# New engine orders for the image-pair loop, and two output buffers in place of four for the experts

## The chip, the core and the metric

The kernel runs on one core of a Trainium2 chip. The metric is the device time of one execution in microseconds (us). Five engines work side by side and meet only through semaphores: PE (TensorE, matmuls into PSUM), DVE (VectorE), ACT (ScalarE), POOL (GpSimd) and SP (SyncE, which here only issues DMAs). Each takes its instructions strictly in its own order, so an instruction that waits holds up all that stand behind it on that engine.

## What is computed

64 images of 196 patches are embedded, 128 text rows join each, a selective scan (state space block) with 16 states for each of 192 channels is added, then a mixture of experts with a shared expert. All is float32. Cut to what matters:

```python
h = concatenate([patch_embedding(x), txt], axis=1)               # 64 x 324 x 192
n = layernorm(h)
Bm, Cm = split(n @ W_bc.T + b_bc)                                # 16 each
delta = softplus((n @ W_1.T) @ W_d.T + b_d)
state = exp(delta * A) * state + delta * Bm * n                  # over the 324 rows of an image
h = h + einsum('bdn,bn->bd', state, Cm)                          # y
n = layernorm(h)
topk, w = top6(sigmoid(n @ Wg.T) + e_bias)                       # of 128 experts, at most 192 rows each
routed[rows of e] += w * ((silu(n @ Wg_e) * (n @ Wu_e)) @ Wd_e)  # for each expert e
h = h + routed + (silu(n @ Wsg) * (n @ Wsu)) @ Wsd               # shared expert, 928 wide
```

## The kernel before, in words

**Stage one** (phase1) takes the images in 32 pairs. Body i of the loop works on several pairs at once: a piece (kind, lag, k) in the dict ORDER treats pair i - lag. Bodies -2 to 2 and 29 to 34 are written out and leave out the pieces of pairs that don't exist; bodies 3 to 28 are a hardware loop of 13 rounds with two bodies in each. ORDER holds for each engine the order of its pieces in a body, written out by hand; it's the whole schedule. The kinds:

- emb_a, emb, emb_stats, emb_scale: patch embedding, its square sums by PE (x_sq is ACT's), its statistics by DVE and ACT, and the scaled rows. Lag -2 and -1.
- ln1 pieces, x1_turn, bc_values, step, softplus: layer norm, transposes, the values B, C and delta of the next pair. Lag -1. The softplus ends on POOL with a memset (L497) that releases du_ready.
- decay (ACT, three exponentials into PSUM), fill_b (POOL, the input of state k), scan (DVE, the recurrence, L662), fill_c (DVE multiplies state k by C, L668, and POOL adds it to y, L507): the 16 states of pair i, lag 0. Decay k waits for fill_c k - 2 of the body, since there are two PSUM buffers; fill_b k waits for the sum k - 4.
- resid, ln2 pieces, x2_turn, gate: lag 1. choose, weigh, count, up_g, up_u: top six experts, their counts, and the shared expert in 8 columns of 116; lag 2. down_a and down: its second product, three row groups, lag 3.
- up_g k: PE waits for DVE's product k - 1, since gate and up share their PSUM banks; ACT loads the silu table and applies it (ag); up_u k: PE waits for ag; DVE multiplies (inter, L754). to_exp loads the other table again.
- warm: PE multiplies the identity by weights, twice, for its clock's sake only.

PSUM has one bank for work (resid, turns, gate, count, bc_values, step, find, warm) and one for sums (down, emb). PE may start a piece in such a bank only when the piece before it in the same bank has been copied out, by ACT in nearly all cases. SP issues the loads of the B and C rows in groups of four states (load_b, load_c), and load_x, load_txt and the stores.

The function pieces filters ORDER for body i. For body -1 it also moves the embedding pieces of lag -2 behind all others.

**Stage two** (phase2) runs over 128 experts with lags in the same way (EXPERT_ORDER). POOL gathers the rows of an expert with two indirect DMAs (token, L1027) into xg, a ring of RING = 4. PE transposes them (turn) and multiplies (up, down), DVE finds the tokens of later experts and writes yo, weighted output rows (L1117), and POOL adds them to the output in memory by two accumulating indirect DMAs (scatter, L1036). The scatter of expert n starts only when that of n - 1 has landed. DVE in body i takes down, up, up, weigh, token, one_hot, dot. SP loads each expert's weights three experts ahead. yo and scatter_idx have four buffers, and DVE writes one when the scatter of four experts before has landed (semaphores added).

## Time and profile before

| | |
|---|---|
| median of 3 runs | 4382.68 us (4380.31 to 4403.4) |
| the profiled execution | 4380.31 us, its span 4378.6 us |
| busy in the span | PE 88%, DVE 75%, ACT 60%, POOL 69% |
| mean granted PE clock | 0.953 of full speed |
| memory traffic | 404.99 MB read, 64.56 MB written |

Busy is the share of the span in which an engine executes. Shares over the whole span mix two stages with different limits, so the stages are read apart. A wait in brackets behind a row is the idle time of that engine just before it, and what ended it. Matmuls overlap, so PE's busy time counts their tails.

### The profile page before, as it was taken

The page shows a single profiled execution, that of the slowest core. Times are in us where ns is not written, and L with a number is a line of the kernel's source. Part 1 is how long each engine was busy: PE and PEld are TensorE (multiplying, and loading weights), DVE is VectorE, ACT ScalarE, POOL GpSimd, SP SyncE. Part 2 cuts the span into 40 slices and gives each one's busy share as a digit, 9 for nine tenths or more (in the row PEclk, how much of TensorE's full clock was granted, in tenths as well). Part 3 has the DMA queues.
Part 4 walks back from the last instruction along what each step waited for, and adds up shares of the span by engine and source line. Part 5 has one row for each costly group of instructions (what it writes and reads, how often), then busy time and mean ns, then how long its engine had stood idle before and what let it go on. Part 6 is the DMA issues. An engine that isn't in the chain of part 4 may idle for free. (4 is left out here: it accounts for less than half of the span.)

```text
span 4378.6 us, 74439 instructions
## 1 busy us (share of the span) xinstructions
...
## 2 busy tenths in 40 slices
...
GB/s 81 86 84 81 104 79 91 97 82 98 84 93 95 82 95 88 91 97 82 93 89 91 97 82 90 81 82 36 16 182 185 169 174 175 177 168 179 176 184 111
DMA packets 243533, 473.54 MB, mean 108 GB/s; under 512 B 39644, under 2 KB 162080, under 8 KB 243220
## 3 DMA queue, kind: packets, MB, share of 16 engines
...
q14 instruction: 156, 1.28, 0.1%
HBM read 404.99 MB, written 64.56 MB: 107 GB/s over the span
## 5 line engine op out<-in xcount | busy, mean ns | idle before, releaser
L507 POOL TENSOR_TENSOR y<-y,state 128x972 f32<-128x972 f32 x448 | 1015.9, 2268 | 341.3 <-DVE state L668 332.9
L486 POOL TENSOR_TENSOR state<-du,b_rows 128x972 f32<-128x972 f32 x512 | 1187.8, 2333 | 3.0
L662 DVE TENSOR_TENSOR_SCAN ps<-ps,state 128x972 f32<-128x972 f32 x512 | 1113.6, 2181 | 61.4 <-ACT ps L530 47.8
L530 ACT ACTIVATE ps<-delta,a_neg 128x324 f32<-128x324 f32 x1536 | 727.2, 521 | 309.5 <-DVE state L668 249.7
L1036 POOL DMA_INDIRECT out_rows<-yo,scatter_idx x256 | 370.0, 1445 | 469.0 <-DMA out_rows<-yo,scatter_idx 391.4
L668 DVE TENSOR_TENSOR state<-ps,c_rows 128x972 f32<-128x972 f32 x512 | 597.8, 1168 | 35.3 <-DVE ps L662 0.5
L782 PE MATMUL ps<-ws_d,inter 116*98 116x192 f32 (+1 forms) x3072 | 535.6, 328 | 16.6 <-issue 10.6
L782 PEld LDWEIGHTS ps<-ws_d,inter 116*98 116x98 f32 (+1 forms) x3072 | 498.0, 174 | 24.5 <-issue 15.7
L754 DVE TENSOR_TENSOR inter<-ag,ps 116x648 f32<-116x648 f32 x256 | 211.5, 826 | 314.5 <-PE ps L767 314.4
L1167 PE MATMUL e_ps<-w_down,e_inter 116*96 116x192 f32 x2048 | 402.6, 356 | 0.7 <-DVE yo L1117 0.7
L764 PE MATMUL ps<-x2f,ws_u 128*116 128x324 f32 x1024 | 344.2, 460 | 49.5 <-ACT ag L638 47.6
L1098 DVE TENSOR_TENSOR e_inter<-e_ag,e_ps 116x384 f32<-116x384 f32 x256 | 141.9, 554 | 309.3 <-ACT e_ag L1062 283.6
L1167 PEld LDWEIGHTS e_ps<-w_down,e_inter 116*96 116x96 f32 x2048 | 358.6, 181 | 11.6 <-issue 1.3
L764 PE MATMUL ps<-x2f,ws_g 128*116 128x324 f32 x1024 | 335.5, 450 | 27.6 <-DVE inter L754 22.2
L1062 ACT ACTIVATE e_ag<-e_ps 116x384 f32<-116x384 f32 x256 | 125.8, 491 | 377.8 <-PE e_ps L1159 366.7
L640 ACT ACT_TABLE_LOAD x256 | 328.4, 1283 | 7.3
L635 ACT ACT_TABLE_LOAD x256 | 328.4, 1283 | 4.5
L1027 POOL DMA_INDIRECT xg<-token_rows,gather_idx x256 | 249.4, 974 | 106.1 <-issue 85.4
L850 PE MATMUL ps<-w_tok,x_in 128*98 128x194 f32 x1536 | 296.1, 344 | 0.0
L764 PEld LDWEIGHTS ps<-x2f,ws_u 128*116 128x116 f32 x1024 | 168.8, 182 | 154.4 <-ACT ag L638 89.3
L1153 PE MATMUL e_ps<-xgt,w_lo 128*116 128x192 f32 x1024 | 254.9, 331 | 1.9 <-ACT xgt L1052 1.9
L850 PEld LDWEIGHTS ps<-w_tok,x_in 128*98 128x98 f32 x1536 | 254.0, 173 | 3.2
...
## 6 DMA issues: line engine op xcount, KB each, us to landing
b_rows<-bc_rows SPq DMA_DIRECT2D x256, 324.0 KB, 5.0
c_rows<-bc_rows SPq DMA_DIRECT2D x256, 324.0 KB, 5.6
w_lo<-in_we_up SPq DMA_DIRECT2D x128, 348.0 KB
w_down<-in_we_down SPq DMA_DIRECT2D x128, 348.0 KB
...
w_hi<-in_we_up SPq DMA_DIRECT2D x256, 116.0 KB
image_cnt<-running_counts SPq DMA_DIRECT2D x256, 81.0 KB
w_lo<-in_we_up SPq DMA_DIRECT2D x128, 116.0 KB
```

The lines of the kernel that those rows point to most:

```text
L486: nc.gpsimd.tensor_tensor(b.state[n % 4][:], b.du[t.p][:], row, ALU.mult).then_inc(input_ready, 1)
L507: nc.gpsimd.tensor_tensor(y, y, b.state[n % 4][:], ALU.add).then_inc(y_added, 1)
L530: ins = nc.scalar.activation(to[:, c * L:c * L + L], b.delta[t.p][:, c, :], ACT.Exp, scale=b.a_neg[:, c, k:k + 1])
L635: nc.scalar.preload_act_table_set(SILU_SET)
L640: nc.scalar.preload_act_table_set(EXP_SET)
L662: nc.vector.tensor_tensor_scan(s, s, b.state[k % 4][:].rearrange("p a t -> p (a t)"), 0.0, ALU.mult, ALU.add).then_inc(scan_done, 1)
L668: nc.vector.tensor_tensor(b.state[k % 4][:], state_ps[k % 2].rearrange("p (a t) -> p a t", a=3), row, ALU.mult).then_inc(c_used, 1)
L764: nc.tensor.matmul(gu_ps[:, q], weights[:, 0, cols], b.x2f[t.p][:, q, :], start=True, stop=False)
L782: mm = nc.tensor.matmul(sums[0:ROWS[k], D * q:D * q + D], b.inter[:, j, q, OFF[k]:OFF[k] + ROWS[k]], b.ws_d[:, j, :], start=(j == 0), stop ...
L850: mm = nc.tensor.matmul(sums[0:98, 196 * c:196 * c + D + 2], b.x_in[:, k, f, at], b.w_tok[:, f, :], start=(f == 0), stop=(f == PC - 1))
L1036: nc.gpsimd.indirect_dma_start(out, bass.IndirectOffsetOnAxis(ap=scatter_idx[t.q][:, q:q + 1], axis=0), yo[t.q][:, q, :], None, compute_op ...
L1167: mm = nc.tensor.matmul(down_ps[:, D * q:D * q + D], inter[t.p][:, f // 2, f % 2, HALF * q:HALF * q + HALF], w_down[t.q][:, f, :], start=( ...
```

## The change

Stage one gets another ORDER for each engine. In the loop each engine still executes the same pieces as often, with these exceptions in lag: decay 0 and fill_b 0 of a pair go to the end of the body before (lag -1), and ACT's part of emb_stats has lag -2 in place of -1. The eight warms stand at other places. pieces no longer moves anything in body -1. In stage two POOL takes the scatter first and gathers with lag -4 in place of -3. yo, scatter_idx and the semaphores added become pairs, indexed by t.p, and the counts waited for follow (pair_uses). The diff, cut to pe, act and sp in full, the beginning of dve and the ends of pool:

```diff
     "pe": (
-        ("down_a", 3, 0), ("down", 3, 0), ("resid", 1, 0), ("down_a", 3, 1), ("down", 3, 1), ("resid", 1, 1), ("down_a", 3, 2), ("down", 3, 2),
-        ("up_g", 2, 0), ("resid", 1, 2), ("up_u", 2, 0), ("emb_a", -2, 0), ("count", 2, 0), ("up_g", 2, 1), ("count", 2, 1), ("emb", -2, 0), ("up_u", 2, 1),
-        ("warm", 2, 1), ("up_g", 2, 2), ("x2_turn", 1, 0), ("find", 2, 0), ("emb_a", -2, 1), ("up_u", 2, 2), ("warm", 2, 2), ("emb", -2, 1),
-        ("x2_turn", 1, 1), ("up_g", 2, 3), ("x2_turn", 1, 2), ("up_u", 2, 3), ("warm", 2, 3), ("x1_turn", -1, 0), ("up_g", 2, 4), ("x1_turn", -1, 1),
-        ("x1_turn", -1, 2), ("up_u", 2, 4), ("bc_values", -1, 0), ("up_g", 2, 5), ("gate", 1, 0), ("warm", 2, 4), ("gate", 1, 1), ("step", -1, 0),
-        ("up_u", 2, 5), ("step", -1, 1), ("up_g", 2, 6), ("warm", 2, 5), ("step", -1, 2), ("up_u", 2, 6), ("warm", 2, 6), ("up_g", 2, 7), ("warm", 2, 7),
-        ("up_u", 2, 7), ("warm", 1, 0)
+        ("down_a", 3, 0), ("down", 3, 0), ("down_a", 3, 1), ("resid", 1, 0), ("down", 3, 1), ("resid", 1, 1), ("down_a", 3, 2), ("down", 3, 2),
+        ("up_g", 2, 0), ("resid", 1, 2), ("up_u", 2, 0), ("count", 2, 0), ("warm", 2, 0), ("count", 2, 1), ("emb_a", -2, 0), ("find", 2, 0), ("up_g", 2, 1),
+        ("emb", -2, 0), ("up_u", 2, 1), ("warm", 2, 1), ("warm", 2, 2), ("x2_turn", 1, 0), ("up_g", 2, 2), ("emb_a", -2, 1), ("up_u", 2, 2), ("emb", -2, 1),
+        ("x2_turn", 1, 1), ("up_g", 2, 3), ("x2_turn", 1, 2), ("up_u", 2, 3), ("warm", 2, 3), ("up_g", 2, 4), ("x1_turn", -1, 0), ("x1_turn", -1, 1),
+        ("up_u", 2, 4), ("warm", 2, 4), ("x1_turn", -1, 2), ("bc_values", -1, 0), ("up_g", 2, 5), ("gate", 1, 0), ("gate", 1, 1), ("up_u", 2, 5),
+        ("warm", 2, 5), ("step", -1, 0), ("step", -1, 1), ("up_g", 2, 6), ("warm", 2, 6), ("step", -1, 2), ("up_u", 2, 6), ("up_g", 2, 7), ("warm", 2, 7),
+        ("up_u", 2, 7)
     ),
     "act": (
-        ("decay", 0, 0), ("decay", 0, 1), ("down", 3, 0), ("decay", 0, 2), ("emb_a", -2, 0), ("resid", 1, 0), ("down", 3, 1), ("decay", 0, 3),
-        ("emb_stats", -1, 0), ("decay", 0, 4), ("resid", 1, 1), ("down", 3, 2), ("up_g", 2, 0), ("decay", 0, 5), ("resid", 1, 2), ("decay", 0, 6),
-        ("to_exp", 2, 0), ("count", 2, 0), ("ln2_stats", 1, 0), ("up_g", 2, 1), ("count", 2, 1), ("to_exp", 2, 1), ("emb_a", -2, 1), ("emb", -2, 0),
-        ("ln2_apply", 1, 0), ("decay", 0, 7), ("ln1_stats", -1, 0), ("up_g", 2, 2), ("to_exp", 2, 2), ("x2_turn", 1, 0), ("ln1_apply", -1, 0),
-        ("decay", 0, 8), ("decay", 0, 9), ("x2_turn", 1, 1), ("up_g", 2, 3), ("x2_turn", 1, 2), ("emb", -2, 1), ("to_exp", 2, 3), ("decay", 0, 10),
-        ("x1_turn", -1, 0), ("up_g", 2, 4), ("x1_turn", -1, 1), ("to_exp", 2, 4), ("x1_turn", -1, 2), ("decay", 0, 11), ("decay", 0, 12),
-        ("bc_values", -1, 0), ("up_g", 2, 5), ("gate", 1, 0), ("decay", 0, 13), ("gate", 1, 1), ("to_exp", 2, 5), ("step", -1, 0), ("decay", 0, 14),
-        ("decay", 0, 15), ("step", -1, 1), ("up_g", 2, 6), ("to_exp", 2, 6), ("step", -1, 2), ("softplus", -1, 0), ("up_g", 2, 7), ("to_exp", 2, 7)
+        ("down", 3, 0), ("decay", 0, 1), ("decay", 0, 2), ("resid", 1, 0), ("down", 3, 1), ("decay", 0, 3), ("decay", 0, 4), ("resid", 1, 1), ("down", 3, 2),
+        ("up_g", 2, 0), ("to_exp", 2, 0), ("resid", 1, 2), ("decay", 0, 5), ("count", 2, 0), ("emb_a", -2, 0), ("count", 2, 1), ("ln2_stats", 1, 0),
+        ("decay", 0, 6), ("up_g", 2, 1), ("emb_a", -2, 1), ("to_exp", 2, 1), ("ln2_apply", 1, 0), ("decay", 0, 7), ("ln1_stats", -1, 0), ("emb", -2, 0),
+        ("up_g", 2, 2), ("x2_turn", 1, 0), ("to_exp", 2, 2), ("decay", 0, 8), ("ln1_apply", -1, 0), ("decay", 0, 9), ("x2_turn", 1, 1), ("up_g", 2, 3),
+        ("to_exp", 2, 3), ("x2_turn", 1, 2), ("decay", 0, 10), ("up_g", 2, 4), ("x1_turn", -1, 0), ("to_exp", 2, 4), ("emb", -2, 1), ("x1_turn", -1, 1),
+        ("decay", 0, 11), ("decay", 0, 12), ("x1_turn", -1, 2), ("bc_values", -1, 0), ("emb_stats", -2, 0), ("up_g", 2, 5), ("gate", 1, 0), ("to_exp", 2, 5),
+        ("gate", 1, 1), ("decay", 0, 13), ("step", -1, 0), ("decay", 0, 14), ("step", -1, 1), ("up_g", 2, 6), ("to_exp", 2, 6), ("step", -1, 2),
+        ("softplus", -1, 0), ("decay", 0, 15), ("up_g", 2, 7), ("to_exp", 2, 7), ("decay", -1, 0)
     ),
     "dve": (
-        ("choose", 2, 0), ("choose", 2, 1), ("choose", 2, 2), ("scan", 0, 0), ("fill_c", 0, 0), ("scan", 0, 1), ("fill_c", 0, 1), ("scan", 0, 2),
-        ("weigh", 2, 0), ("fill_c", 0, 2), ("scan", 0, 3), ("scan", 0, 4), ("fill_c", 0, 3), ("weigh", 2, 1), ("fill_c", 0, 4), ("up_u", 2, 0),
-        ("ln2_stats", 1, 0), ("scan", 0, 5), ("find_a", 2, 0), ("ln2_apply", 1, 0), ("emb_scale", -1, 0), ("fill_c", 0, 5), ("up_u", 2, 1),
-        ("ln1_stats", -1, 0), ("find", 2, 0), ("scan", 0, 6), ("ln1_apply", -1, 0), ("fill_c", 0, 6), ("scan", 0, 7), ("fill_c", 0, 7), ("up_u", 2, 2),
...
+        ("choose", 2, 0), ("choose", 2, 1), ("choose", 2, 2), ("scan", 0, 0), ("scan", 0, 1), ("fill_c", 0, 0), ("fill_c", 0, 1), ("scan", 0, 2),
+        ("weigh", 2, 0), ("fill_c", 0, 2), ("scan", 0, 3), ("fill_c", 0, 3), ("scan", 0, 4), ("weigh", 2, 1), ("find_a", 2, 0), ("fill_c", 0, 4),
+        ("scan", 0, 5), ("ln2_stats", 1, 0), ("up_u", 2, 0), ("emb_scale", -1, 0), ("find", 2, 0), ("fill_c", 0, 5), ("scan", 0, 6), ("ln2_apply", 1, 0),
+        ("up_u", 2, 1), ("ln1_stats", -1, 0), ("fill_c", 0, 6), ("ln1_apply", -1, 0), ("scan", 0, 7), ("fill_c", 0, 7), ("scan", 0, 8), ("up_u", 2, 2),
...
     ),
     "pool": (
-        ("fill_c", 0, 0), ("fill_b", 0, 0), ("fill_b", 0, 1), ("fill_b", 0, 2), ("fill_b", 0, 3), ("fill_c", 0, 1), ("fill_b", 0, 4), ("fill_c", 0, 2),
...
-        ("softplus", -1, 0), ("fill_c", 0, 15)
+        ("fill_b", 0, 1), ("fill_b", 0, 2), ("fill_b", 0, 3), ("fill_c", 0, 0), ("fill_c", 0, 1), ("fill_b", 0, 4), ("fill_c", 0, 2), ("fill_b", 0, 5),
...
+        ("fill_c", 0, 11), ("fill_b", 0, 14), ("fill_c", 0, 12), ("fill_b", 0, 15), ("fill_c", 0, 13), ("fill_c", 0, 14), ("softplus", -1, 0),
+        ("fill_b", -1, 0), ("fill_c", 0, 15)
     ),
     "sp": (
-        ("load_b", 0, 1), ("load_x", -2, 0), ("store_out", 3, 0), ("store_out", 3, 1), ("load_c", 0, 1), ("load_b", 0, 2), ("store_out", 3, 2),
-        ("load_txt", -1, 0), ("store_mid", 2, 0), ("load_b", 0, 3), ("load_c", 0, 2), ("load_c", 0, 3), ("bc_values", -1, 0), ("load_b", -1, 0),
-        ("load_c", -1, 0)
+        ("load_x", -2, 0), ("store_out", 3, 0), ("load_b", 0, 1), ("store_out", 3, 1), ("load_c", 0, 1), ("store_out", 3, 2), ("store_mid", 2, 0),
+        ("load_txt", -1, 0), ("load_b", 0, 2), ("load_b", 0, 3), ("load_c", 0, 2), ("load_c", 0, 3), ("bc_values", -1, 0), ("load_c", -1, 0),
+        ("load_b", -1, 0)
     ),
...
 def pieces(engine, i):
-    todo = [x for x in SCHEDULE[engine] if (PAIRS - 1 if x[0] in ("find_a", "find") else 0) <= i - x[1] < PAIRS]
-    return sorted(todo, key=lambda x: x[1] == -2 and x[0][:3] == "emb") if i == FIRST_BODY + 1 else todo
+    return [x for x in SCHEDULE[engine] if (PAIRS - 1 if x[0] in ("find_a", "find") else 0) <= i - x[1] < PAIRS]
...
+    def pair_uses(self):
+
+        return 2 * self.h + self.q // 2
+
 EXPERT_ORDER = {
     "sp": (("load_find", -7), ("load_up", -3), ("load_down", -3)),
-    "pool": (("token", -3), ("scatter", 2)),
+    "pool": (("scatter", 2), ("token", -4)),
     "act": (("dot", 0), ("up", 0, 0), ("up", 0, 1), ("turn", -1)),
...
-    gather_idx, scatter_idx = (ring(RING, name, [HALF, 2], U32) for name in ("gather_idx", "scatter_idx"))
+    gather_idx, scatter_idx = ring(RING, "gather_idx", [HALF, 2], U32), ring(2, "scatter_idx", [HALF, 2], U32)
...
-    yo = ring(RING, "yo", [HALF, 2, D])
+    yo = ring(2, "yo", [HALF, 2, D])
...
-    added = [sem(f"added{p}") for p in range(RING)]
+    added = [sem(f"added{p}") for p in range(2)]
...
                         pool.wait_ge(yo_ready, t.v + 1)
                         before = t.plus(-1)
-                        wait(pool, added[before.q], 32 * before.h + 32)
+                        wait(pool, added[before.p], 32 * before.pair_uses() + 32)
                         pool.sem_inc(waited, 1)
                         for q in range(2):
-                            nc.gpsimd.indirect_dma_start(out, bass.IndirectOffsetOnAxis(ap=scatter_idx[t.q][:, q:q + 1], axis=0), yo[t.q][:, q, :], None, compute_op=ALU.add).then_inc(added[t.q], 16)
+                            nc.gpsimd.indirect_dma_start(out, bass.IndirectOffsetOnAxis(ap=scatter_idx[t.p][:, q:q + 1], axis=0), yo[t.p][:, q, :], None, compute_op=ALU.add).then_inc(added[t.p], 16)
-            for p in range(RING):
-                pool.wait_ge(added[p], 32 * E // RING)
+            for p in range(2):
+                pool.wait_ge(added[p], 32 * E // 2)
...
                     elif kind == "down":
                         dve.wait_ge(down_full, t.v + 1)
                         dve.wait_ge(weight_ready, t.v + 1)
-                        wait(dve, added[t.q], 32 * t.h)
-                        nc.vector.tensor_tensor(yo[t.q][:], down_ps.rearrange("p (q d) -> p q d", q=2),
+                        wait(dve, added[t.p], 32 * t.pair_uses())
+                        nc.vector.tensor_tensor(yo[t.p][:], down_ps.rearrange("p (q d) -> p q d", q=2),
-                        nc.vector.tensor_copy(scatter_idx[t.q][:], tokens[:, :, bass.ds(t.v, 1)].rearrange("p q o -> p (q o)")).then_inc(scatter_ready, 1)
+                        nc.vector.tensor_copy(scatter_idx[t.p][:], tokens[:, :, bass.ds(t.v, 1)].rearrange("p q o -> p (q o)")).then_inc(scatter_ready, 1)
```

## Rows read from the trace of the kernel before

**Rows 1.** Windows of the whole core: start and end, us, busy us of each engine (instructions), clock, DMA, GB/s.

```profile
2106.47:2195.74 89.27, 85.16 (x467) 60.73 (x466) 78.63 (x111) 73.94 (x128) 75.18 (x35) 1.00 0.35 92
369.01:2744.33 2375.32, 2232.46 (x12118) 1586.56 (x12117) 2074.71 (x2887) 1923.27 (x3302) 1953.06 (x885) 0.99 0.34 90
3222.08:4370.00 1147.92, 1028.62 (x7032) 925.95 (x7028) 675.24 (x1848) 256.83 (x752) 606.95 (x500) 0.94 0.72 172
```

**Rows 2.** Timeline of POOL, line L497: start us, duration us, engine, line, operation, wait before.

```profile
369.01 0.10 POOL L497 MEMSET delta<- 128x3 f32 x1 [0.15 <-POOL du L494]
...
2106.18 0.10 POOL L497 MEMSET delta<- 128x3 f32 x1 [0.15 <-POOL du L494]
...
2195.44 0.10 POOL L497 MEMSET delta<- 128x3 f32 x1 [0.15 <-POOL du L494]
...
2744.33 0.10 POOL L497 MEMSET delta<- 128x3 f32 x1 [0.15 <-POOL du L494]
```

**Rows 3.** Timeline of DVE, line L717, in two neighbouring bodies.

```profile
2106.34 0.95 DVE L717 SCALAR_TENSOR_TENSOR ch<-gt,e_bias 128x768 f32<-128x768 f32 x1
...
2197.91 2.99 DVE L717 SCALAR_TENSOR_TENSOR ch<-gt,e_bias 128x768 f32<-128x768 f32 x1 [2.24 <-issue]
```

**Rows 4.** Timeline of PE in the body that starts at 2106.47 us.

```profile
2166.53 0.50 PE L806 MATMUL ps<-ident,xn 98*128 98x98 f32 x3 [0.71 <-ACT xf L599]
...
2174.89 0.81 PE L833 MATMUL ps<-w_tok,ident 128*128 128x324 f32 x2 [0.73 <-ACT gt L633]
...
2178.40 0.81 PE L862 MATMUL ps<-bcv,wd 32*128 32x324 f32 x2 [0.64 <-ACT gt L633]
...
2194.73 0.81 PE L833 MATMUL ps<-w_tok,ident 128*128 128x324 f32 x2
```

**Rows 5.** Timeline of POOL, line L1036, the first scatter of an expert's two.

```profile
3222.08 1.49 POOL L1036 DMA_INDIRECT out_rows<-yo,scatter_idx  x1 [2.37 <-DVE scatter_idx L1119]
...
4157.06 1.46 POOL L1036 DMA_INDIRECT out_rows<-yo,scatter_idx  x1 [3.28 <-DMA out_rows<-yo,scatter_idx]
...
4287.20 1.45 POOL L1036 DMA_INDIRECT out_rows<-yo,scatter_idx  x1 [2.62 <-DMA out_rows<-yo,scatter_idx]
...
4368.06 1.41 POOL L1036 DMA_INDIRECT out_rows<-yo,scatter_idx  x1 [2.75 <-DMA out_rows<-yo,scatter_idx]
```

**Rows 6.** Waits of the whole span: engine, line, waited for: us in total, times, longest us.

```profile
POOL out_rows L1036 <- DMA out_rows<-yo,scatter_idx: 391.4, 116, 5.1
```

**Rows 7.** Lines view: group xcount | busy us, mean ns of one | idle before, releaser.

```profile
L635 ACT ACT_TABLE_LOAD x256 | 328.4, 1283 | 4.5
L638 ACT ACTIVATE ag<-ps 116x648 f32<-116x648 f32 x256 | 182.1, 711 | 49.9 <-PE ps L767 45.4
L552 ACT ACTIVATE h<-ps 98x384 f32<-98x384 f32 (+1 forms) x96 | 47.0, 489 | 234.8 <-PE ps L784 234.8
L618 ACT ACTIVATE soft<-ps,bd 128x324 f32<-128x324 f32 x96 | 50.2, 523 | 0.0
L625 ACT ACTIVATE soft<-soft 128x972 f32<-128x972 f32 x32 | 32.4, 1013 | 3.7
L662 DVE TENSOR_TENSOR_SCAN ps<-ps,state 128x972 f32<-128x972 f32 x512 | 1113.6, 2181 | 61.4 <-ACT ps L530 47.8 <-POOL state L486 13.6
L754 DVE TENSOR_TENSOR inter<-ag,ps 116x648 f32<-116x648 f32 x256 | 211.5, 826 | 314.5 <-PE ps L767 314.4
```

**Rows 8.** Timeline of POOL and of ACT around the first pair's scan.

```profile
106.00 0.10 POOL L497 MEMSET delta<- 128x3 f32 x1 [0.15 <-POOL du L494]
...
118.97 1.43 ACT L530 ACTIVATE ps<-delta,a_neg 128x324 f32<-128x324 f32 x3
```

**Rows 9.** Timeline of PE in stage two, after a gather's wait and without one.

```profile
3423.31 0.42 PE L1141 MATMUL e_ps<-ident,xg 96*128 96x96 f32 x1 [3.50 <-DMA xg<-token_rows,gather_idx]
...
3424.01 5.33 PE L1167 MATMUL e_ps<-w_down,e_inter 116*96 116x192 f32 x16
...
3702.22 2.77 PE L1167 MATMUL e_ps<-w_down,e_inter 116*96 116x192 f32 x16
```

More of the change, by code:

```diff
@@ L83 @@
-        ("weigh", 2, 0), ("fill_c", 0, 2), ("scan", 0, 3), ("scan", 0, 4), ("fill_c", 0, 3), ("weigh", 2, 1), ("fill_c", 0, 4), ("up_u", 2, 0),
-        ("ln2_stats", 1, 0), ("scan", 0, 5), ("find_a", 2, 0), ("ln2_apply", 1, 0), ("emb_scale", -1, 0), ("fill_c", 0, 5), ("up_u", 2, 1),
-        ("ln1_stats", -1, 0), ("find", 2, 0), ("scan", 0, 6), ("ln1_apply", -1, 0), ("fill_c", 0, 6), ("scan", 0, 7), ("fill_c", 0, 7), ("up_u", 2, 2),
-        ("scan", 0, 8), ("fill_c", 0, 8), ("scan", 0, 9), ("up_u", 2, 3), ("fill_c", 0, 9), ("scan", 0, 10), ("fill_c", 0, 10), ("up_u", 2, 4),
@@ L87 @@
-        ("scan", 0, 11), ("fill_c", 0, 11), ("scan", 0, 12), ("fill_c", 0, 12), ("scan", 0, 13), ("fill_c", 0, 13), ("up_u", 2, 5), ("scan", 0, 14),
-        ("fill_c", 0, 14), ("up_u", 2, 6), ("emb_stats", -2, 0), ("scan", 0, 15), ("fill_c", 0, 15), ("up_u", 2, 7)
+        ("choose", 2, 0), ("choose", 2, 1), ("choose", 2, 2), ("scan", 0, 0), ("scan", 0, 1), ("fill_c", 0, 0), ("fill_c", 0, 1), ("scan", 0, 2),
+        ("weigh", 2, 0), ("fill_c", 0, 2), ("scan", 0, 3), ("fill_c", 0, 3), ("scan", 0, 4), ("weigh", 2, 1), ("find_a", 2, 0), ("fill_c", 0, 4),
@@ new lines @@
+        ("scan", 0, 5), ("ln2_stats", 1, 0), ("up_u", 2, 0), ("emb_scale", -1, 0), ("find", 2, 0), ("fill_c", 0, 5), ("scan", 0, 6), ("ln2_apply", 1, 0),
+        ("up_u", 2, 1), ("ln1_stats", -1, 0), ("fill_c", 0, 6), ("ln1_apply", -1, 0), ("scan", 0, 7), ("fill_c", 0, 7), ("scan", 0, 8), ("up_u", 2, 2),
+        ("fill_c", 0, 8), ("scan", 0, 9), ("up_u", 2, 3), ("fill_c", 0, 9), ("scan", 0, 10), ("fill_c", 0, 10), ("up_u", 2, 4), ("scan", 0, 11),
+        ("emb_stats", -2, 0), ("scan", 0, 12), ("fill_c", 0, 11), ("fill_c", 0, 12), ("up_u", 2, 5), ("scan", 0, 13), ("fill_c", 0, 13), ("scan", 0, 14),
```

6 lines of the change are left out of this document (3 added, 3 removed).

## The prediction

> **What bounds the kernel now.** First the windows by stage [rows 1]: from 369 to 2744 us the loop over image pairs runs, PE busy 94% of the time at a granted clock of 0.99 (2.4 GHz), DVE 87%, ACT 81%, POOL 82%. From 3222 us the experts run, PE busy 90%, POOL 53%. One engine sets neither end alone, so the order of waits has to be read.
>
> Stage one, by POOL's memset that ends each pair's softplus (row L497), once per body [rows 2]: 26 bodies take 2744.33 - 369.01 = 2375.3 us, 91.36 each, but they alternate: 89.26 in the one that is shown, so about 93.5 in its neighbours. The program repeats two bodies, and the long one holds the jump back: DVE stands 2.24 us with nothing to wait for and its first operation takes 2.99 us where it takes 0.95 in the other body [rows 3]. These 4.3 us return as 4.4 us of period. In the short body PE is the pacer: busy 85.16 of 89.27 us [rows 1]. Counted from the start of one piece to the start of the next, which leaves out the overlapping tails that the view calls busy, its pieces take 84.1 us and its pauses 5.2. The largest pauses are at the one work bank in PSUM [rows 4]: 0.73 us after the first gate, 0.64 after the second, 0.71 between two x1 turns. Elsewhere the order puts other work between a matmul group and the copy that frees its bank: a resid between down 0 and the next down_a, a warm (two dummy matmuls, about 0.95 us) between up_u 7 and down_a [rows 4].
>
> Stage two, by POOL's scatters: 127 intervals from 3222.08 to 4368.06 us, 9.02 us each [rows 5]. POOL waits 391 us in 116 of them for the scatter before to land, at most 5.1 us at a time [rows 6], beside 5.7 us of its own for two scatters and two gathers with their gaps; PE's busy 1028.6 us are 8.0 an expert [rows 1], and it waits up to 3.5 us for a gather [rows 9]. So the chain scatter, landing, next scatter is the bound. An interval goes up to 5.7 + 5.1 = 10.8 us, and 15 in a row from 4157.06 to 4287.20 average 8.68. Beside SP's issues in the same timeline, the long ones see two bursts of expert weights, the short ones a single one.
>
> **The change, part by part.** (1) The orders of stage one. Each engine executes the same pieces in the loop, eight warms too, so no work goes; what changes is who stands behind whom. I walk one short body with durations of before: a decay is three exponentials, 1.43 us [rows 8]; a table load 1.28; silu 0.71; a down copy 0.49; softplus 2 x 1.01; a step two copies of 0.52, together 0.95; scan 2.18; up_u on DVE 0.83 [rows 7]. A copy starts about 0.2 us after PE passes on from its matmul group, and PE resumes 0.06 us after the copy: with gate's copies of 0.56 that makes the 0.8 between the groups, nearly all of the 0.73 listed [rows 4]. With DVE's last up_u as zero, PE now pauses at:
> - down_a 1, directly behind down 0 in the same bank: 0.2 + 0.49 + 0.06 = 0.75 us (resid 0 stood between).
> - warm 0 behind count 0: ACT finishes resid 2 at 26.0 and decay 5 at 27.5, copies count 0 until 28.0; PE came at 27.05: 1.0.
> - up_g 1: PE comes at 33.0, but DVE now runs scan 5 and the layer norm statistics ahead of up_u 0 and gives inter 0 at 33.97: 1.0.
> - x1_turn 1 directly behind x1_turn 0 (up_g 4 stood between), whose copy is behind silu 4: 0.86.
> - bc_values: the copy of x1_turn 2 is now behind decays 11 and 12, 2 x 1.43 us: 1.5.
> - gate 1 directly behind gate 0 (a warm stood between): 1.1.
> - step 1 directly behind step 0 (up_u 5 stood between): its copies take 0.95 us, in all 1.2.
> - up_g 7 directly behind up_u 6 (a warm stood between): 0.1 + 0.83 + 0.06 = 1.0 for DVE's product.
> - up_u 7: behind step 2 ACT has softplus (2.1), decay 15 (1.43), a load and silu; ag comes at 93.5, PE at 91.9: 1.7.
> - down_a 0 directly behind up_u 7 (the last warm stood between): 1.0.
>
> Together 11.1, and 1.2 for turns and steps that now follow a warm in the same bank at 0.23 each: 12.3 for 5.2, +7.1 us, a short body of 96.4. In the long body DVE's 4.3 us again delay scan 0 and so inter 0; they give back the 0.5 us that scan 1 waits in the walk: 100.2 for 93.7. Mean +6.9. Over 26 bodies that is 179 us, over bodies 2, 29 and 30, which carry nearly the same pieces, 21, and 3 for body 31: **+203**. Below: if each pause that the walk charges to ACT's or DVE's queue (5.2 us) vanishes and only the six adjacent ones stay, +1.9 a body, +55 in all. Above: DVE and POOL have 10 and 14 us idle in a body [rows 1] and can't become the bound, so +9 a body, +260.
>
> Decay 0 and fill_b 0 moved to the end of the body before: fill_b 0 (2.3 us) now precedes the last fill_c, and both lie beside DVE's choose (5.6 us), which scan 0 awaits in any case; nothing gained, and the y sum reaches resid at 3 us, needed at 9.7. POOL's 75 busy us [rows 1] leave room. SP: load_b 1 and load_c 1 go past store_out 0 and 1, which wait for PE's downs; c lands at some 22 us for a use at 27, b at 13 for 15: hidden by 2 us; without that cover a fill_b waits, up to 2 us. load_txt, load_b 2 and 3 stand behind store_mid and land 7 us or more ahead.
>
> (2) The start. Without the sort in pieces, the embedding of pair 1 (four groups, some 16 us with its copies) precedes pair 0's turns. Before, the same work stood behind them and held decay 0 until 118.97 although the softplus was done at 106.00 [rows 8]. The delay changes place: x1_turn 0 comes 13 us later and decay 0 directly after its softplus, at about 119. Value 0, from -3 to +5 us.
>
> (3) Stage two, POOL's order. A gather with lag -4 behind the scatter is the same endless sequence as lag -3 ahead of it: scatter of i - 2, gather of i + 4. Cost 0. That the gather starts earlier would be the mistake here.
>
> (4) yo and its indices in two buffers. DVE's down of expert n waits for the landing of scatter n - 2, not n - 4. DVE queues up, weigh, token, one_hot and dot behind it, and PE's next down waits for yo. Before, DVE was up to two experts ahead; now it is released when scatter n - 1 starts, one interval early enough for scatter n. From that release PE's next down can start after at most 8.0 + 0.7 us for yo, against an interval of 9.02: PE doesn't bound it. What may move is the phase of the weights' bursts against the scatter. I expect one burst in each interval, near the landing: 9.15, +16 us; bounds 8.68 (-43) and, with the long kind every second time, 9.5 (+60). The last scatters of before ran from a backlog, with a wait of 2.75 us behind 3.1 of their own [rows 5]; now three or so come at PE's 8.0: +6.
>
> PE's clock: after a pause of 3.5 us for a gather the next matmuls of 192 columns ran at the lower level, sixteen of them in 5.33 us, not 2.77 [rows 9]. No pause of the walk is over 1.7 us, and stage one kept 0.99 with pauses to 0.73 and, at the jump, 1.8. I leave the clock as it is. "TensorE: Matmul & The Clock Gate" of the Trainium skill, in Part 1, tells of a second way to lose it, many small pauses between groups that send the gate to and fro; by that rule the result would be the clock rival below, and the 0.99 of stage one so far speaks against it.
>
> Sum against the profiled execution of 4380.3 us (span 4378.6; the median of three runs is 4382.7): 203 + 0 + 0 + 16 + 6 = 225, **about 4605 us**.
>
> **Rivals.**
> - Half the pauses. ACT's or DVE's queue runs ahead of my walk and covers them, +3 a body: 90 + 20, 4490 us. For it: each pause rests on a few tenths. Against: six are two neighbours in one bank or one product, which no queue covers.
> - The clock gives way in stage one. At the 0.94 that stage two has [rows 1], PE's 85.2 us become 5.4 us longer, a further +160: 4765. For it: the pauses double. Against: none is long.
> - Two yo buffers starve the scatter, intervals near 10.4: +170 in stage two, 4770. It needs PE cold every time.
> - The other side: the jump is hidden. The new order gives DVE idle time, and if the 4.3 us of the long body fall into it they are gone: -4.4 in 13 bodies, -57 us, and 4325 if new pauses don't eat it. It decides below +2.2 us a body of pauses. Against: inter 0 is late already in the walk, right after the jump.
> - The change does nothing: orders so alike that pauses only move, phase two bound by the same chain: 4385.
>
> **How the numbers follow.** Forecast 0.66, half 0.14, clock 0.04, starved scatter 0.04, hidden jump 0.07, nothing 0.05. This kernel can be told from no change at about 0.5%, 22 us: slower 0.88, same 0.05, faster 0.07. The range, 4440 to 4700, takes in the half case and the upper bounds of stage one; the likeliest's own is 4540 to 4670.
>
> **What the profile after would show.** Memsets 96 and 100 us apart, or 98 each; PE busy near 88% in the loop; pauses of about 1 us at step 1, gate 1, bc_values, up_g 7 and down_a 0; clock still 0.99; scan 0 first at about 120 us; the experts' first scatter some 200 us later, its intervals between 8.7 and 9.5 and more even, PE's waits for gathers gone and DVE's for a landing in their place. Wrong if the bodies take under 93 us, or if stage two moves by over 60.

## The result: 377 us slower, and the profile after

The changed kernel takes **4759.75 us** (median of three, 4747.87 to 4792.27) where the kernel before takes 4382.68: ratio 1.0861, 95% interval 1.0764 to 1.096. The forecast was 4605, range 4440 to 4700. The sign is right, the size is not: +377 us for +222. Where runs of one kernel differ by more than 1.5%, those within 1.5% of the fastest are compared.

The profiled execution (4760.4 us) splits at the same marks as the one before. First the windows of the whole core: one body of the loop, a slow body, the loop, the experts; columns as in [rows 1].

```profile
2588.61:2690.59 101.98, 87.89 (x468) 61.30 (x470) 86.00 (x112) 72.59 (x126) 74.47 (x34) 0.98 0.30 81
...
1016.92:1125.37 108.45, 94.49 (x468) 64.32 (x470) 84.68 (x112) 72.72 (x126) 74.44 (x34) 0.92 0.27 76
...
395.27:3099.99 2704.72, 2330.27 (x12118) 1618.93 (x12120) 2226.91 (x2887) 1888.30 (x3276) 1936.47 (x884) 0.97 0.30 79
...
3616.35:4750.00 1133.65, 1024.36 (x7032) 915.91 (x7028) 665.21 (x1848) 256.40 (x752) 602.99 (x499) 0.96 0.74 175
```

Then the timeline of POOL: the memsets that answer to [rows 2] and the first and last scatter, for [rows 5].

```profile
118.57 0.10 POOL L496 MEMSET delta<- 128x3 f32 x1 [0.16 <-POOL du L493]
...
395.27 0.10 POOL L496 MEMSET delta<- 128x3 f32 x1 [0.15 <-POOL du L493]
...
3616.35 1.49 POOL L1039 DMA_INDIRECT out_rows<-yo,scatter_idx  x1 [2.37 <-DVE scatter_idx L1122]
...
4748.46 1.40 POOL L1039 DMA_INDIRECT out_rows<-yo,scatter_idx  x1 [2.73 <-DMA out_rows<-yo,scatter_idx]
```

Up to the loop +26.3 us (395.27 for 369.01), the loop +329.4 (2704.7 for 2375.3, 104.0 a body for 91.4), the last bodies +38.6, the scatters -13.9 (1132.1 for 1146.0): +380.4. To the first scatter that is +394 where the forecast had +203.

The window of the loop names the suspect: DVE executes the same 2887 instructions in 2226.9 us, not 2074.7, 5.9 us a body more. Its groups in the loop, first before, then after (group xcount | busy us, mean ns | idle before):

```profile
L735 DVE SCALAR_TENSOR_TENSOR ch<-gt,mask 128x768 f32<-128x768 f32 x26 | 30.6, 1178 | 0.0
L652 DVE SCALAR_TENSOR_TENSOR stat<-stat 128x6 f32<-128x6 f32 (+1 forms) x78 | 12.9, 165 | 2.7
L651 DVE SCALAR_TENSOR_TENSOR stat<-stat 128x6 f32<-128x6 f32 (+1 forms) x78 | 12.8, 165 | 2.7
L650 DVE TENSOR_TENSOR stat<-stat 128x6 f32<-128x6 f32 (+1 forms) x78 | 12.0, 153 | 0.0
```

```profile
L661 DVE TENSOR_TENSOR_SCAN ps<-ps,state 128x972 f32<-128x972 f32 x416 | 906.2, 2183 | 75.9 <-ACT ps L529 75.6
...
L649 DVE TENSOR_TENSOR stat<-stat 128x6 f32<-128x6 f32 (+1 forms) x78 | 80.2, 1028 | 4.3 <-ACT stat L517 4.2
L734 DVE SCALAR_TENSOR_TENSOR ch<-gt,mask 128x768 f32<-128x768 f32 x26 | 77.9, 2995 | 0.0
L651 DVE SCALAR_TENSOR_TENSOR stat<-stat 128x6 f32<-128x6 f32 (+1 forms) x78 | 64.6, 829 | 2.7
L650 DVE SCALAR_TENSOR_TENSOR stat<-stat 128x6 f32<-128x6 f32 (+1 forms) x78 | 50.9, 653 | 2.7
```

The three operations of a Newton step (of the reciprocal square roots) work on six columns or four and take four to seven times their time on average; L734 is weigh 0. The scans, which read PSUM and SBUF, keep their time (2183 ns, before 2180). The timelines of DVE, POOL and PE in the body that starts at 2588.61 show how:

```profile
2633.99 1.17 DVE L667 TENSOR_TENSOR state<-ps,c_rows 128x972 f32<-128x972 f32 x1
2635.42 2.16 DVE L649 TENSOR_TENSOR stat<-stat 128x6 f32<-128x6 f32 x1 [0.26 <-ACT stat L517]
2637.62 2.16 DVE L650 SCALAR_TENSOR_TENSOR stat<-stat 128x6 f32<-128x6 f32 x1
2639.81 2.16 DVE L651 SCALAR_TENSOR_TENSOR stat<-stat 128x6 f32<-128x6 f32 x1
2642.01 0.17 DVE L710 SCALAR_TENSOR_TENSOR stat<-mean_var,stat 128x6 f32<-128x6 f32 x1
...
2635.32 2.24 POOL L506 TENSOR_TENSOR y<-y,state 128x972 f32<-128x972 f32 x1 [5.12 <-DVE state L667]
2637.52 4.43 POOL L485 TENSOR_TENSOR state<-du,b_rows 128x972 f32<-128x972 f32 x2
...
2648.51 1.76 PE L763 MATMUL ps<-x2f,ws_g 128*116 128x324 f32 x4 [3.90 <-DVE inter L753]
```

fill_c 6 (L667) wakes POOL for three operations in a row. The three DVE operations of the Newton step, whose inputs are all in SBUF, then end at 2637.58, 2639.78 and 2641.97 us, where POOL's sum ends at 2637.56 and its two fillings, 4.43 us together, at 2641.95. What is 0.5 us alone takes 6.6; scan 7, fill_c 7, scan 8 and up_u 2 stand behind it, and PE waits 3.90 us for inter 2 (the product of up_u 2) before up_g 3 (the expectations below call it up_g 4, one too far). The Trainium skill, "SBUF — State Buffer", section "SBUF: two separate sides", has the rule: DVE and GpSimd share a pair of SBUF ports as an exclusive lock, held for a whole instruction, which a DVE operation with two SBUF inputs needs against a GpSimd operation that reads SBUF. The trace agrees: 2.16 us for each operation beside POOL's, 0.17 for L710 at 2642.01 when POOL is done.

The other pauses of PE in this body, for [rows 4]:

```profile
2590.23 2.84 PE L781 MATMUL ps<-ws_d,inter 116*98 116x192 f32 x16 [0.93 <-DVE inter L753]
2596.91 2.84 PE L781 MATMUL ps<-ws_d,inter 116*98 116x192 f32 x16 [0.58 <-ACT h L551]
2618.37 0.81 PE L832 MATMUL ps<-w_tok,ident 128*128 128x324 f32 x2 [0.95 <-ACT cnt L567]
2633.83 0.47 PE L807 MATMUL ps<-ident,x 98*128 98x98 f32 x3 [1.13 <-ACT x L592]
2659.06 0.50 PE L805 MATMUL ps<-ident,xn 98*128 98x98 f32 x3 [0.71 <-ACT xf L598]
2664.24 1.88 PE L855 MATMUL ps<-xf,wbc 128*96 128x324 f32 x6 [1.29 <-ACT xf L598]
2670.52 0.90 PE L816 MATMUL ps<-wg,x2f 128*98 128x128 f32 x6 [0.91 <-ACT gt L632]
2677.19 0.81 PE L861 MATMUL ps<-bcv,wd 32*128 32x324 f32 x2 [1.04 <-ACT soft L617]
2684.84 1.35 PE L763 MATMUL ps<-x2f,ws_g 128*116 128x324 f32 x4 [0.93 <-DVE inter L753]
2689.21 1.35 PE L763 MATMUL ps<-x2f,ws_u 128*116 128x324 f32 x4 [1.26 <-ACT ag L637]
```

Nine of the ten that the forecast named are there within 0.5 us: down_a 0 and 1, count 0, x1_turn 1, bc_values, gate 1, step 1, up_g 7, up_u 7. up_g 1 doesn't wait. Two are there that it did not name, 1.13 us at x2_turn 0 and the 3.90.

In stage two the waits of the whole span (for [rows 6]) have changed as forecast: POOL's wait for a landing is shorter in total (266.9 us for 391.4), DVE waits for a landing, PE for yo, and no row of PE for a gather is left (before 104.3 us, 46 times).

```profile
DVE yo L1120 <- DMA out_rows<-yo,scatter_idx: 325.8, 113, 6.6
POOL out_rows L1039 <- DMA out_rows<-yo,scatter_idx: 266.9, 75, 5.4
...
PE e_ps L1170 <- DVE yo L1120: 98.6, 56, 4.4
```

### The profile page after: what moved, and what is told of

Read it like the earlier page. It is cut to its first block and busy times, and to the rows that moved or that the text cites. A ratio compares the mean times of both kernels' runs of the same rounds, so it can differ in the third digit from the quotient of the medians.

```text
span 4758.6 us, 74520 instructions
## 1 busy us (share of the span) xinstructions
PE 3971.8 (83%) x22114; PEld 2963.9 (62%) x22114; DVE 3441.9 (72%) x5523; ACT 2596.9 (55%) x4807; POOL 2997.6 (63%) x1609
## 3 DMA queue, kind: packets, MB, share of 16 engines
q14 instruction: 156, 1.28, 0.1%
## 5 line engine op out<-in xcount | busy, mean ns | idle before, releaser
L661 DVE TENSOR_TENSOR_SCAN ps<-ps,state 128x972 f32<-128x972 f32 x512 | 1115.2, 2183 | 131.8 <-ACT ps L529 100.6
L485 POOL TENSOR_TENSOR state<-du,b_rows 128x972 f32<-128x972 f32 x512 | 1164.1, 2290 | 10.4 <-POOL delta L496 7.1
L1039 POOL DMA_INDIRECT out_rows<-yo,scatter_idx x256 | 369.5, 1443 | 458.7 <-DMA out_rows<-yo,scatter_idx 266.9
L667 DVE TENSOR_TENSOR state<-ps,c_rows 128x972 f32<-128x972 f32 x512 | 591.0, 1164 | 22.2 <-DVE ps L661 0.5
L781 PE MATMUL ps<-ws_d,inter 116*98 116x192 f32 (+1 forms) x3072 | 549.0, 333 | 63.3 <-DVE inter L753 24.6
L763 PE MATMUL ps<-x2f,ws_g 128*116 128x324 f32 x1024 | 366.4, 484 | 170.7 <-DVE inter L753 165.9
L763 PEld LDWEIGHTS ps<-x2f,ws_g 128*116 128x116 f32 x1024 | 175.7, 189 | 292.0 <-DVE inter L753 205.2
L1060 ACT ACTIVATE tw<-logit 96x2 f32<-96x2 f32 x128 | 26.0, 203 | 582.0 <-DVE logit L1110 570.2
L1120 DVE TENSOR_TENSOR yo<-e_ps,weight 96x384 f32<-96x384 f32 x128 | 70.8, 553 | 328.3 <-DMA out_rows<-yo,scatter_idx 325.8
L637 ACT ACTIVATE ag<-ps 116x648 f32<-116x648 f32 x256 | 181.9, 710 | 187.9 <-PE ps L766 185.9
```

Of the source, the lines that this page charges most:

```text
L485: nc.gpsimd.tensor_tensor(b.state[n % 4][:], b.du[t.p][:], row, ALU.mult).then_inc(input_ready, 1)
L661: nc.vector.tensor_tensor_scan(s, s, b.state[k % 4][:].rearrange("p a t -> p (a t)"), 0.0, ALU.mult, ALU.add).then_inc(scan_done, 1)
L667: nc.vector.tensor_tensor(b.state[k % 4][:], state_ps[k % 2].rearrange("p (a t) -> p a t", a=3), row, ALU.mult).then_inc(c_used, 1)
L763: nc.tensor.matmul(gu_ps[:, q], weights[:, 0, cols], b.x2f[t.p][:, q, :], start=True, stop=False)
L781: mm = nc.tensor.matmul(sums[0:ROWS[k], D * q:D * q + D], b.inter[:, j, q, OFF[k]:OFF[k] + ROWS[k]], b.ws_d[:, j, :], start=(j == 0), stop ...
L1039: nc.gpsimd.indirect_dma_start(out, bass.IndirectOffsetOnAxis(ap=scatter_idx[t.p][:, q:q + 1], axis=0), yo[t.p][:, q, :], None, compute_op ...
```

## Experiments

Each time is a median, with its ratio to the runs of before on the same chip.

**Which stage.** Each half of the diff alone on the kernel before: all orders and `pieces`, then `EXPERT_ORDER` and the rings of two.

> The kernel before with only the orders of stage one and the order of the start taken from the changed kernel; stage two as before. Theory 1 (all of the loss is in stage one; its first scatter came 394 us later, at 3616 instead of 3222 us): 4770 to 4790 us, bodies of 102 to 106 us. Rival (the stages work on each other, as the order of the start moves work and the late stores meet the first gathers): less than 4700.

> The kernel before with only stage two taken from the changed kernel: two yo buffers, two sets of scatter indices, a gather with lag 4 behind the scatter. Theory 1 (the last scatter came 1132 us behind the first, and 1146 before): 14 us less than before, 4369 us. Rival, the forecast's term: 16 to 22 us more, 4400. A second rival: no difference, the 14 us are the luck of one execution.

Stage one alone: 4787.0 us, 1.0904 (1.0878 to 1.093), +400. Stage two alone: 4367.6, 0.9953 (0.9939 to 0.9968), -19: a small gain, clear of the spread of these runs. The two halves sum to +381 for +377 measured, so the stages are separate.

**DVE's operations beside POOL's.** First the Newton step left out of both kernels:

```
-                link(nc.vector.tensor_tensor(s[:, 0, :], s[:, 5, :], s[:, 5, :], ALU.mult))
-                link(nc.vector.scalar_tensor_tensor(s[:, 1, :], s[:, 0, :], -0.5, s[:, 4, :], ALU.mult, ALU.mult))
-                link(nc.vector.scalar_tensor_tensor(s[:, 3, :], s[:, 1, :], 1.5, s[:, 5, :], ALU.add, ALU.mult))
```

> The changed kernel without the Newton step that sharpens the reciprocal square roots of the three normalizations: DVE leaves out three operations of 128x6 or 98x4 elements in each of three chains a body (nine instructions), and ScalarE writes its own guess where their result stood. In the changed kernel's loop they take 195.7 us, 7.5 a body, where before they took 37.7, 1.5 a body; single ones last 2.16 us and end together with an operation of POOL. Theory 1 (these stretched operations are on the path and make the pause of 3.9 us ahead of up_g 4): bodies of 96 to 98 us, in all 4560 to 4620 us. Rival (the pauses come from the order of PE and ACT alone, the stretching only fills idle time of DVE): bodies of 102 and more, 4740 to 4780.

> The kernel before with the same nine small operations left out. They take 1.5 us a body there and DVE has some 10 us idle. Theory 1: 4370 to 4385 us, hardly less than before, so that what the same edit gives in the changed kernel is the stretching. Rival (the chain of dependent steps itself is on the path in either kernel): 4383 less 40 us or more.

The changed kernel falls to 4612.8 us (1.0497; 1.0448 to 1.0545), 147 less; the kernel before stays (4383.1, 0.9985; 0.9967 to 1.0004). Then one exchange of neighbours, with all work kept, in either direction:

```
 after:   - ("ln1_stats",-1,0), ("fill_c",0,6), ("ln1_apply",-1,0), ("scan",0,7)
          + ("ln1_stats",-1,0), ("ln1_apply",-1,0), ("fill_c",0,6), ("scan",0,7)
 before:  - ("scan",0,6), ("ln1_apply",-1,0), ("fill_c",0,6), ("scan",0,7)
          + ("scan",0,6), ("fill_c",0,6), ("ln1_apply",-1,0), ("scan",0,7)
```

> The changed kernel with one pair of neighbours in DVE's order exchanged: the second half of the layer norm ahead of the scan (its Newton step) goes ahead of fill_c 6 instead of behind it. No work is left out. fill_c 6 releases three operations of POOL in a row (y sum, fill_b 6, fill_b 7; 6.7 us), and the Newton step behind it ran against them at 2.16 us an operation. Theory 1 (DVE operations that read two tiles of SBUF wait for the end of POOL's operation): these run in 0.2 us again, the pause ahead of up_g 4 falls from 3.9 us to under 1, and the time falls to 4600 to 4660 us. Rival (the operations are slow for another reason, such as their place behind batch norm statistics): nothing changes, 4740 to 4780.

> The kernel before with one exchange in DVE's order: the layer norm's Newton step behind fill_c 6 instead of ahead of it, as the changed kernel has it. fill_c 6 releases two operations of POOL here (y sum and a filling, 4.5 us). Theory 1 (DVE operations of two SBUF tiles wait for POOL's operation to end): two of the three run at about 2.2 us, DVE's busy time rises by 4 us a body, and since DVE has some 10 us idle the time rises by less, 20 to 110 us. Rival (no port wait): 4375 to 4395 and DVE's busy time unchanged.

On the changed kernel the exchange gives 113 us: 4646.5 (1.0595; 1.0569 to 1.0621); DVE's busy time in the loop falls by 120.5 us. DVE's timeline there, the same step with POOL idle, and PE's, whose wait before up_g 3 is 0.34 us for 3.90:

```profile
1321.03 0.17 DVE L650 TENSOR_TENSOR stat<-stat 128x6 f32<-128x6 f32 x1 [1.33 <-ACT stat L518]
1321.23 0.17 DVE L651 SCALAR_TENSOR_TENSOR stat<-stat 128x6 f32<-128x6 f32 x1
1321.43 0.17 DVE L652 SCALAR_TENSOR_TENSOR stat<-stat 128x6 f32<-128x6 f32 x1
...
1330.56 1.35 PE L764 MATMUL ps<-x2f,ws_g 128*116 128x324 f32 x4 [0.34 <-DVE inter L754]
```

On the kernel before it costs between 130 and 221 us: its four runs took 4513, 4577, 4602 and 4604, so there is no interval. The two lower ones have their middle at 4545, +162; the median of all four, 4589.7, is the +207 that an expectation below uses. DVE's busy time in the loop rises by 132.5 us. Timelines of DVE, POOL and PE:

```profile
1514.40 0.16 DVE L650 TENSOR_TENSOR stat<-stat 128x6 f32<-128x6 f32 x1
1514.59 0.17 DVE L651 SCALAR_TENSOR_TENSOR stat<-stat 128x6 f32<-128x6 f32 x1
1514.79 2.12 DVE L652 SCALAR_TENSOR_TENSOR stat<-stat 128x6 f32<-128x6 f32 x1
1516.94 2.17 DVE L711 SCALAR_TENSOR_TENSOR stat<-mean_var,stat 128x6 f32<-128x6 f32 x1
...
1514.64 2.24 POOL L507 TENSOR_TENSOR y<-y,state 128x972 f32<-128x972 f32 x1 [3.55 <-DVE state L668]
1516.85 2.25 POOL L486 TENSOR_TENSOR state<-du,b_rows 128x972 f32<-128x972 f32 x1
...
1523.28 1.35 PE L764 MATMUL ps<-x2f,ws_g 128*116 128x324 f32 x4 [3.21 <-DVE inter L754]
```

Two operations start ahead of POOL's, two last until the ends of POOL's. The cost is above the upper end that I had expected (110 us) in each run: DVE's idle time did not absorb it. That it lies at other places of the body is my reading.

POOL's order alone from before, on the changed kernel:

> The changed kernel with POOL's order alone from before (fill_b 4 behind fill_c 1 and so on, one filling at a time rather than in pairs). Theory 1 (what counts is which DVE operations fall beside which of POOL's): the stretched operations change by some us a body and the time with them, in either direction, 4650 to 4800 us, and the sum of DVE's busy time in the loop tells the direction. Rival (POOL's order has no part in it): 4745 to 4775 and DVE's busy time unchanged at 85.6 us a body.

4742.9 us (1.082; 1.0778 to 1.0862), 17 less, which is within the spread of the runs, while DVE's busy time rises from 2227 to 2268 us. Neither theory: the sum of the stretching does not tell the time. That its place does is my reading.

**PE's six adjacent pauses.** Six pieces between neighbours, put back on three kernels with the stretching present or away, and taken out of the kernel before:

```
 ("down",3,0), + ("resid",1,0), ("down_a",3,1) ... ("x1_turn",-1,0), + ("up_g",2,4), ("x1_turn",-1,1)
 ("gate",1,0), + ("warm",2,4), ("gate",1,1), ("step",-1,0), + ("up_u",2,5), ("step",-1,1)
 ("up_u",2,6), + ("warm",2,6), ("up_g",2,7) ... ("up_u",2,7), + ("warm",2,5)
```

> The changed kernel with six pieces of PE's order put back between the neighbours that the change had brought together: resid 0 between down 0 and down_a 1, up_g 4 between x1_turn 0 and 1, a warm between gate 0 and 1, up_u 5 between step 0 and 1, a warm between up_u 6 and up_g 7, a warm behind up_u 7. The forecast charged these six pauses with 0.75 + 0.86 + 1.1 + 1.2 + 1.0 + 1.0 = 5.9 us a body. Theory 1 (the pauses add up, as the forecast has it): 5 to 6 us a body less over 29 bodies, 4590 to 4620 us. Rival (DVE's stretched operations pace the body, and time won on PE in one place is waited for in another): 4700 or more.

> The same six pieces put back in the kernel without the Newton steps (4613 us). Leaves out the same nine operations of DVE. Theory 1 (pauses and stretching are two separate terms that add): 4450 to 4480 us, 70 to 95 us above before, which is left for the other four pauses (count 0, bc_values, up_g 1, up_u 7) and the tail. Rival (they overlap, so that either cure gives what both give): 4570 to 4613.

> The changed kernel with the layer norm's Newton step ahead of fill_c 6 (4647 us) and the six pieces of PE put back. No work left out. Alone on the changed kernel the six pieces gave nothing (4756). Theory (they only count where DVE's stretched operations no longer pace the body, as in the kernel without Newton steps, where they gave 62 us): 4570 to 4600 us. Rival (the 62 us came from the Newton steps that were left out): 4630 to 4660.

> The kernel before with only the six pieces of PE's order taken out from between their neighbours, to the places that they have in the changed kernel. The forecast's price is 5.9 us a body. Theory 1 (a pause of PE is paid in full where PE is the pacer): 5 to 6 us a body, 4530 to 4560 us. Rival (as on the changed kernel, where putting the six back gave nothing, part of it is hidden by other engines): 4400 to 4500.

Out of the kernel before they cost 193 us: 4576.4 (1.0442; 1.0424 to 1.046), 6.7 us for each of 29 bodies; the forecast's price was 5.9. The granted clock of that loop is 0.97, for 0.99 before, so the price holds some of the clock's too. Back on the changed kernel they give nothing: 4756.0 (1.0827). With the Newton step left out they give 62 (4550.6, 1.0368), with it moved 49 (4597.7, 1.0479), less than expected. So a pause is paid in full on the kernel before and not on the changed one; that another ring of waits paces it there is my reading of it.

**Do the two causes add?** Both on the kernel before:

> The kernel before with both single changes: the six pieces of PE taken out from between their neighbours (alone 4576, +193) and DVE's Newton step behind fill_c 6 (alone 4590, +207). Theory 1 (PE's pauses and DVE's stretched operations cover each other in part, as on the changed kernel, where putting the six back gave nothing while the stretching was there): 4600 to 4680 us. Rival (they add): 4760 to 4800, which is the whole loss of stage one (4787).

4756.8 us (1.083; 1.0803 to 1.0857): +367, where 193 + 162 are 355 (323 to 414 with the spread of the exchange). My theory fell. The time is 3 us short of the rival's 4760 to 4800, and what the rival says holds: they add. Seven moved pieces are enough on the kernel before for nine tenths of stage one's +400. That the changed kernel loses its time in the same way is not shown: with both undone there, 213 us remain (4597.7), and the make-up differs. The windows of the loops with the six pieces out, with the exchange, and with both have a clock of 0.97, 0.96 and 0.93, where the changed kernel has 0.97; the last two rows are neighbouring bodies of the kernel with both:

```profile
373.47:2913.38 2539.91, 2297.02 (x12116) 1620.64 (x12116) 2112.49 (x2887) 1923.17 (x3302) 1953.41 (x885) 0.97 0.32 84
...
380.07:2910.20 2530.13, 2309.74 (x12116) 1613.96 (x12115) 2207.24 (x2887) 1929.78 (x3302) 1954.06 (x885) 0.96 0.32 85
...
390.11:3095.60 2705.49, 2389.80 (x12118) 1659.27 (x12116) 2221.82 (x2887) 1928.01 (x3302) 1954.26 (x884) 0.93 0.30 79
...
1117.18:1221.66 104.48, 93.64 (x466) 64.52 (x466) 85.12 (x112) 74.16 (x127) 75.16 (x34) 0.92 0.30 79
1221.66:1322.81 101.15, 88.78 (x466) 62.89 (x466) 83.86 (x112) 74.09 (x127) 75.14 (x34) 0.97 0.31 82
```

**The pauses behind ScalarE's queue.** Moved back on kernels derived from the changed one, and made on the last kernel:

```
 + ("x1_turn",-1,2), ("decay",0,11), ("decay",0,12) - ("x1_turn",-1,2)
 + ("count",2,0), ("decay",0,5) - ("count",2,0)        + ("decay",0,15), ("step",-1,1) ... - ("decay",0,15)
 dve: + ("up_u",2,0), ("scan",0,5), ("ln2_stats",1,0) - ("up_u",2,0)
```

> The kernel without the Newton steps and with the six pieces of PE put back (4551 us, bodies of 96.9 us), and now the four pauses that the forecast charged to queues are undone as well: on ScalarE count 0 ahead of decay 5, x1_turn 2 ahead of decays 11 and 12, decay 15 ahead of step 1, and on DVE up_u 0 ahead of scan 5. The forecast charged them with 1.0 + 1.5 + 1.7 + 1.0 = 5.2 us a body. Theory 1 (with the stretching away, the forecast's ten pauses are what is left): bodies of 92 to 93 us, 4400 to 4440 us. Rival (decays and scans follow each other through two banks and pace the body themselves; a piece moved ahead of a decay delays the scans behind it): 4500 to 4550 us.

> The kernel without the Newton steps and with the six pieces of PE put back (4551 us), with three of the four changes of queue order and decay 15 left where the changed kernel has it: count 0 ahead of decay 5, x1_turn 2 ahead of decays 11 and 12, up_u 0 ahead of scan 5. With decay 15 ahead of step 1 too it took 4734 us: in that trace ScalarE waits 3.6 us at decay 15 for DVE, DVE 5.1 us at up_u 5 for PE, and PE 3.6 us at step 1 for ScalarE. Theory 1 (decay 15 alone closed that ring, the other three help): 4480 to 4540 us. Rival (any piece moved ahead of a decay delays the scans): 4560 or more.

> The changed kernel with the Newton step ahead of fill_c 6 and the six pieces of PE put back (4598 us), with x1_turn 2 ahead of decays 11 and 12 on ScalarE. The largest pause of PE left is the 2.4 us at bc_values for these two decays. No work left out. Theory 1: 1.5 to 2.5 us a body less, 4530 to 4555 us. Rival (the decays then come later and the scans with them): 4590 or more.

> The same, with two more of the forecast's pauses made on ScalarE: x1_turn 2 behind decays 11 and 12 (1.5 us at bc_values) and decay 15 behind the softplus (1.7 us at up_u 7). Theory 1 (the forecast's price): 2 to 3 us a body more than the kernel with both single changes, 60 to 90 us. Rival (decays and scans pace the body, so a copy behind two decays costs nothing or helps the scans): within 30 us of it.

All four changes, with the Newton step left out and the six pieces back: 4733.7 us (1.078), 183 worse than without the four. The waits in its trace close a ring, in the timelines of PE, DVE and ScalarE:

```profile
1402.58 1.44 PE L859 MATMUL ps<-bcv,wd 32*128 32x324 f32 x2 [3.64 <-ACT soft L618]
...
1395.98 0.83 DVE L751 TENSOR_TENSOR inter<-ag,ps 116x648 f32<-116x648 f32 x1 [5.06 <-PE ps L764]
...
1400.22 1.44 ACT L530 ACTIVATE ps<-delta,a_neg 128x324 f32<-128x324 f32 x3 [3.63 <-DVE state L665]
```

Without decay 15's move: 4583.8 (1.0465), still 33 worse, so that one piece costs 150. x1_turn 2 alone, with the Newton step moved: 4665.3 (1.0638), 68 worse. But made on the kernel before, with both causes, two of the same pauses cost some 40 (4797.2, 1.0908; 1.0844 to 1.0971, which still touches the interval without them), between my 60 to 90 and the rival's 30. As I read it, a copy put ahead of a decay delays the scans behind it, and what it is worth depends on where the other three engines stand. All four changes on the kernel with the step moved and the six pieces back:

> The same with the four changes of queue order on ScalarE and DVE. No work left out. Theory 1: bodies near 93 to 95 us, 4430 to 4500 us. Rival (decays and scans pace the body): 4550 to 4600.

4820.8 (1.0995), the slowest of all, 223 above the kernel without the four changes: both theories fell. The granted clock of its profiled execution is 0.913, for 0.954 without them.

**A version that beats both.** The kernel before with the new stage two is 4367.6 us. One exchange more on DVE, `+ ("weigh",2,1), ("fill_c",0,3) - ("weigh",2,1)`:

> The kernel before with the new stage two (4368 us), and in DVE's order weigh 1 one place earlier, ahead of fill_c 3, which releases POOL: three small operations of weigh 1 that take 1.54 and 1.94 us there end together with POOL's and would take 0.4 and 0.2. Theory (DVE's port waits matter in the kernel before too, since it comes late to up_u in the long body): 10 to 40 us less than 4368. Rival (DVE has 10 us idle in a body there): 4360 to 4375.

4361.7 us (0.9952; 0.9935 to 0.9969), the same as without it. DVE's busy time in the loop falls from 2074 to 2035 us, as expected, and the time does not follow: the rival holds.

## Why the prediction was right or wrong, point by point

- **The sign and the cause by place**: right. Stage one alone costs 400 us.
- **The step that failed: "DVE and POOL have 10 and 14 us idle in a body [rows 1] and can't become the bound", and with it the term +203 and its upper end of +260.** The first scatter came 394 us later. The walk took every DVE operation at its duration from before. In the new order the Newton steps and weigh 0 meet POOL's operations: +5.9 us a body on DVE. Moving one Newton step away from them gives 113 us of the total, leaving all Newton steps out 147. [rows 3] held the warning: L717 at 2197.91 starts 0.09 us behind a POOL operation (2197.82) and takes 2.99, in the other body it starts ahead of POOL and takes 0.95. I put all of the 4.3 us down to the jump back; 2.24 are the jump, 2.04 the port.
- **The size of the rest agrees, the walk behind it does not.** With the Newton steps left out the loop is 198 us longer than before (2573.7 us), where the forecast had +179. But the six pauses that it priced at 171 us give only 62 there, 49 with the step moved. So the near agreement is luck in part.
- **The ten pauses**: nine are in the trace at their places. Their price holds roughly on the kernel before, 193 us for six of them, 171 forecast. On the changed kernel undoing them gives nothing; that they overlap with DVE's lateness there is my reading.
- **The clock stays at 0.99**: wrong. It is 0.97 in the loop; behind the 3.90 us pause the first four matmuls of up_g 3 take 1.76 us for 1.35, and in the slow body above two such groups take 2.40 and 2.51. If all bodies took 102.4 like the undisturbed pairs, the loop would be 42 us shorter (26 x 104.03 - 26 x 102.4). So the clock rival's 4765 us lies beside the measured 4760 by luck: it had +160 for a clock of 0.94.
- **The long and the short body stay 4 us apart**: wrong, 102.0 and 102.7 in the undisturbed pairs. L716, which was L717, takes 1.95 us at 2590.09 and 1.65 behind the jump at 2694.61, so the port's part of the difference is gone. DVE's 2.44 us at the jump itself are still there, and what covers them was not looked into.
- **The start costs nothing**: decay 0 starts at 118.70 us and scan 0 at 121.09, near the forecast's 119 and 120, but the bodies up to the loop lose 26 us and the last ones 39, where the +203 had 7 and 17 for them.
- **Stage two +16, tail +6**: wrong in sign, -19 us alone, inside the bounds of -43 to +60. The mechanism is there (DVE waits for landings, PE for yo), the mean interval fell to 8.91 us (1132.1 / 127) instead of rising to 9.15, and the last scatters still come 5.8 us apart. Why the interval fell is not shown.
- **POOL's order of gather and scatter is the same sequence, cost 0**: nothing speaks against it, but it was not run alone.
- **No work goes**: not quite. In the loop ScalarE executes 3276 instructions for 3302: 26 table loads of 1.28 us fewer, one a body. The walk did not count this, and no run tells what it is worth.

Left open: with the Newton step left out and the six pieces back, 4551 us stand 168 above before. Nothing that I tried on the changed kernel brought them back, though seven pieces moved on the kernel before make +367. The new orders of ScalarE and of DVE were never put on the kernel before by themselves, which leaves them as the untested suspects. Nor was the clock's share measured by itself.
